# Moving normalisation, rotation and the output bias to GpSimd, and a PSUM copy to ScalarE, in a fused transformer block

### What is the reference?

```python
def attn_a(x, Wq, bq, Wk, bk, Wv, bv, Wo, bo):
    q = (x @ Wq + bq).reshape(B, T, H, D).transpose(0, 2, 1, 3)
    k = x @ Wk + bk
    v = x @ Wv + bv
    q = apply_rope(q)          # turns the first half of each head
    k = apply_rope(k)
    att = einsum('bhqd,bkd->bhqk', q, k) / sqrt(D)
    att = softmax(where(causal, att, -inf))
    out = einsum('bhqk,bkd->bhqd', att, v)
    return out.reshape(B, T, C) @ Wo + bo

x = x + attn_a(layernorm(x), ...)
x = x + ffn(layernorm(x), ...)       # gates, then attention with 16 experts
x = x + attn_b(layernorm(x), ...)    # linear recurrence
x = x + ffn(layernorm(x), ...)
```

### Which lines change?

In the first stage groups 1, 2 and 3 are normalised and rotated by GpSimd, in the place of VectorE; group 0 stays. In the second stage the normalisation of groups 0, 3 and 2 moves as well. The product with Wo is copied from PSUM by ScalarE without the bias, and GpSimd adds the bias to X and then the product, where VectorE added the bias in the copy and GpSimd the sum. `STEP_WORK` and the plan of the maxima are unchanged.

```diff
--- before.py
+++ after.py
@@ -240,6 +240,10 @@
 SIDE = side_plan()
 
 
+def normalised_by_pool(stage, g):
+    return (stage, g) in ((STAGE_A, 1), (STAGE_A, 2), (STAGE_A, 3), (STAGE_F0, 0), (STAGE_F0, 3), (STAGE_F0, 2))
+
+
 def misc_order():
 
     def of_step(chain, at, step):
@@ -627,6 +631,33 @@
                 a, b = GT * g, GT * g + GT
                 pool.wait_ge(var_ready, NORM.n(stage, g) + 1)
                 pool.tensor_tensor(rstd[:, a:b], var_eps[:, a:b], minus_half[:, 0:GT], ALU.pow).then_inc(rstd_ready, 1)
+                if normalised_by_pool(stage, g):
+                    normalise(stage, g)
+
+            def normalise(stage, g):
+                n = NORM.n(stage, g)
+                pool.wait_ge(rstd_ready, n + 1)
+                if n >= 2:
+                    pool.wait_ge(misc_ready, MISC.n("xT", *NORM.keys[n - 2]) + 1)
+                for t in range(GT * g, GT * g + GT):
+                    last = pool.tensor_scalar(xn[:, GT * (n % 2) + t - GT * g, :], X[:, t, :], mean_var[:, t, 0:1],
+                                              rstd[:, t:t + 1], ALU.subtract, ALU.mult)
+                last.then_inc(xn_ready, 1)
+
+            def rotate(g):
+                pool.wait_ge(proj_copied, 2 * (g + 1))
+                a, b = GT * g, GT * g + GT
+                qk = qkv[:, :, 0:D + HD].rearrange("p t (h d) -> p t h d", d=HD)
+                q2 = HH // 2
+                hs = [P, GT, H + 1, q2]
+                c = cos_t[:, a:b, :].rearrange("p t (o d) -> p t o d", o=1)
+                sn = sin_t[:, a:b, :].rearrange("p t (o d) -> p t o d", o=1)
+                pool.tensor_tensor(turn_c[:, :, :, :], qk[:, :, :, 0:HH], c.broadcast_to([P, GT, H + 1, HH]), ALU.mult)
+                pool.tensor_tensor(turn_s[:, :, :, 0:q2], qk[:, :, :, q2:HH], sn[:, :, :, 0:q2].broadcast_to(hs), ALU.mult)
+                after(pool.tensor_tensor(turn_s[:, :, :, q2:HH], qk[:, :, :, 0:q2],
+                                         sn[:, :, :, q2:HH].broadcast_to(hs), ALU.mult))
+                pool.tensor_copy(v_ones[:, a:b, 0:HD], qkv[:, :, D + HD:D + 2 * HD])
+                after(pool.tensor_tensor(qk[:, :, :, 0:HH], turn_c[:, :, :, :], turn_s[:, :, :, :], ALU.add))
 
             def inverse_norm(layer, g):
 
@@ -655,7 +686,6 @@
             pool.dma_start(w_b[:, :], B_mat).then_inc(b_loaded, 16)
             pool.dma_start(w_c[:, :], C_mat).then_inc(b_loaded, 16)
             pool.dma_start(w_p[:, :], W_fromP).then_inc(b_loaded, 16)
-            inverse_std(STAGE_A, 1)
 
             pool.iota(expert_no[:, :], pattern=[[1, E]], base=0, channel_multiplier=0,
                       allow_small_or_imprecise_dtypes=True).then_inc(consts, 1)
@@ -715,7 +745,7 @@
             for place in places():
                 for chain, at, step in SIDE.get(place, ()):
                     if chain == "prep" and step == 5:
-                        pool.wait_ge(turned, at[0] + 1)
+                        rotate(*at)
                         split_keys(*at)
                         split_queries(*at)
                     elif chain == "split":
@@ -725,8 +755,11 @@
                         pool.tensor_tensor(sim_sq[:, :], sim_sq[:, :], minus_half[:, :], ALU.pow).then_inc(sim_pow, 1)
                     elif chain == "finish" and step == 3:
                         pool.wait_ge(wo_copied, AT[at[0]] + 1)
+                        if AT[at[0]] == 0:
+                            pool.wait_ge(tab_loaded, 16 * 3)
+                        after(pool.tensor_tensor(X[:, at[0], :], X[:, at[0], :], b_o[:, :], ALU.add))
                         pool.tensor_tensor(X[:, at[0], :], X[:, at[0], :], wo_out[:, :], ALU.add).then_inc(x_new, 1)
-                    elif step == 0 and chain in ("prep", "gate", "scan") and (chain, at) != ("prep", (1,)):
+                    elif step == 0 and chain in ("prep", "gate", "scan"):
                         inverse_std(FFN_STAGE[at[0]] if chain == "gate" else STAGE_B if chain == "scan" else STAGE_A, at[-1])
                     elif chain == "gate" and step == 1:
                         inverse_norm(*at)
@@ -795,6 +828,11 @@
                     sums_copy(i)
                 elif step == 2:
                     attT_copy(i)
+                elif step == 3:
+                    take("wo", i)
+                    if AT[i]:
+                        act.wait_ge(x_new, AT[i])
+                    act.activation(wo_out[:, :], misc[:, 0:D], ACT.Copy).then_inc(wo_copied, 1)
 
             def gate(layer, g, step):
                 n = nth(layer, g)
@@ -1353,11 +1391,11 @@
                 a, b = GT * g, GT * g + GT
                 if step == 0:
                     moments(STAGE_A, g)
-                elif step == 1:
+                elif step == 1 and not normalised_by_pool(STAGE_A, g):
                     normalise(STAGE_A, g)
                 elif step in (3, 4):
                     add_bias(g, step - 3)
-                    if step == 4:
+                    if step == 4 and g == 0:
                         dve.wait_ge(proj_copied, 2 * (g + 1))
                         rotate(g)
                 elif step == 5 and g == 0:
@@ -1448,11 +1486,6 @@
                                                  den[:, :, c].rearrange("p a (r o) -> p a r o", o=1)
                                                  .broadcast_to([P, HB, HALVES, HD]), ALU.mult)
                     last.then_inc(att_ready, 1)
-                elif step == 2:
-                    take("wo", i)
-                    if AT[i]:
-                        dve.wait_ge(x_new, AT[i])
-                    dve.tensor_tensor(wo_out[:, :], misc[:, 0:D], b_o[:, :], ALU.add).then_inc(wo_copied, 1)
 
 
             for g in range(NG):
@@ -1554,7 +1587,8 @@
                 if step == 0:
                     moments(stage, g)
                 elif step == 1:
-                    normalise(stage, g)
+                    if not normalised_by_pool(stage, g):
+                        normalise(stage, g)
                     dve.wait_ge(xn_ready, NORM.n(stage, g) + 1)
                     for t in range(a, b):
                         row = xn[:, GT * (NORM.n(stage, g) % 2) + t - a, :]
```

### What does the profiler show before the change?

How to read it: one execution, slowest core, us unless ns; L and a number is a source line. 1 busy time by engine, 2 the same in 40 slices (tenths; PEclk the granted TensorE clock), 3 DMA queues, 4 the chain that set the end, 5 groups by cost and what they waited for, 6 DMA issues and landing times.

```text
span 1213.7 us, 17415 instructions
## 1 busy us (share of the span) xinstructions
PE 1059.7 (87%) x5970; PEld 602.1 (50%) x5970; DVE 812.1 (67%) x2063; ACT 625.0 (51%) x1274; POOL 207.2 (17%) x302
## 2 busy tenths in 40 slices
PE   3888888888999988978999988898879899889996
PEld 2532232222222222326777765655556677667764
DVE  5677779989988887726666455665576766455443
ACT  1354456566788877862333256545424333255544
POOL 3022123511000000001000033413130000043333
PEclk9997789989999999988999989999989999999999
DMA  4000001100001000002333100010012233000000
GB/s 132 1 1 1 1 2 35 36 2 2 1 1 53 1 1 2 1 16 90 123 122 121 36 1 1 1 54 1 2 52 89 104 123 121 18 1 10 9 9 10
DMA packets 18232, 42.06 MB, mean 35 GB/s; under 512 B 3008, under 2 KB 7664, under 8 KB 18144
## 3 DMA queue, kind: packets, MB, share of 16 engines
q1 hardware_dynamic: 16160, 39.98, 9.8%
q10 hardware_dynamic: 1696, 0.56, 0.2%
q0 software_dynamic: 288, 0.41, 0.2%
HBM read 39.57 MB, written 1.31 MB: 34 GB/s over the span
## 4 chain that ended last, share of the span: by engine, by line
PE 64%; DVE 21%; ACT 8%; issue 5%; POOL 2%; DMA 0%; ACTq 0%; POOLq 0%; DVEq 0%
PE psum L1184 21%; PE psum L1064 10%; DVE m_part L1424 9%; PE psum L1262 6%; PE psum L1045 6%; PE psum L1016 5%; PE psum L1217 4%; PE psum L967 4%; PE psum L1252 3%; DVE fm L1645 2%; ACT o_sb L908 2%; ACT probs L783 2%; DVE xn L1339 1%; PE psum L1023 1%; DVE stats L1326 1%
## 5 line engine op out<-in xcount | busy, mean ns | idle before, releaser
L1424 DVE TENSOR_REDUCE m_part<-psum 128x1 f32<-128x384 f32 (+4 forms) x620 | 346.8, 617 | 68.3 <-PE psum L1016 51.7
L783 ACT ACTIVATE probs<-psum 128x512 f32<-128x512 f32 x544 | 293.7, 602 | 147.2 <-PE psum L1045 116.6
L1016 PE MATMUL psum<-kT,after_q 56*128 56x128 bf16 (+3 forms) x832 | 194.3, 330 | 28.6 <-DVE m_part L1424 24.3
L1045 PE MATMUL psum<-after_q,kT 59*128 59x512 bf16 x544 | 176.4, 403 | 19.2 <-ACT probs L783 17.5
L884 ACT ACTIVATE xs_halves<-after_a 128x512 fp32r<-128x512 f32 x128 | 80.9, 632 | 158.5 <-DVE after_a L1539 85.6
L1064 PE MATMUL psum<-probs,v_ones 128*32 128x512 f32 x1088 | 155.2, 645 | 0.0
L1262 PE MATMUL psum<-w_expert_o,aoT 128*128 128x512 f32 x384 | 122.4, 434 | 23.2 <-ACT after_q L924 8.6
L1548 DVE TENSOR_TENSOR xs_halves<-after_a,xs_halves 128x512 fp32r<-128x512 f32 x128 | 89.1, 696 | 72.5 <-ACT xs_halves L884 72.5
L1184 PE MATMUL psum<-xs_halves,w_expert_q 128*128 128x512 f32 x384 | 116.6, 413 | 21.1 <-ACT xs_halves L884 16.5
L1045 PEld LDWEIGHTS psum<-after_q,kT 59*128 59x128 bf16 x544 | 42.0, 95 | 158.3 <-ACT probs L783 110.8
L681 POOL TENSOR_TENSOR qkv<-o_sb,v_ones 128x512 f32<-128x512 f32 x32 | 41.1, 1285 | 449.8 <-ACT v_ones L908 449.8
(11 more groups left out here) (215 smaller groups left out, 1200.1 us busy)
## 6 DMA issues: line engine op xcount, KB each, us to landing
rb<-rw_rows SPq DMA_DIRECT2D x43, 512.0 KB, 3.6
turn<-rw_rows SPq DMA_DIRECT2D x21, 512.0 KB, 3.7
X<-in_L_attn_a_x_dram SPq DMA_DIRECT2D x4, 256.0 KB, 6.5
out_dram<-X SPq DMA_DIRECT2D x4, 256.0 KB, 2.3
rw_rows<-rwT ACTq DMA_DIRECT2D x8, 32.0 KB, 1.6
sq_junk<-in_L_attn_b_W_U_dram POOLq DMA_DIRECT2D x1, 128.0 KB, 3.4
w_v<-in_L_attn_b_W_V_dram POOLq DMA_DIRECT2D x1, 128.0 KB, 6.0
w_qkv<-in_L_attn_a_Wq_dram ACTq DMA_DIRECT2D x1, 64.0 KB, 2.9
```

What stands on the lines that cost most here:

```text
L783: act.activation(probs[:, n % P_RING, :], st_bank(n), ACT.Exp, scale=SCALE_A).then_inc(probs_ready, 1)
L1016: last = pe.matmul(mx_bank(n)[:, w * a:w * a + w], qT[lo:lo + QK_ROWS, AT[i] % Q_RING, P * (j0 + a):P * (j0 + a) + P], kT[lo:lo + QK_ROWS, ...
L1045: last = pe.matmul(st_bank(n), kT[lo:lo + ST_ROWS, P * j:P * j + P], qT[lo:lo + ST_ROWS, AT[i] % Q_RING, w * x:w * x + w], start=True, sto ...
L1424: dve.tensor_reduce(m_part[:, j0:j0 + nj, r, piece], mx_bank(n)[:, 0:nj * nk * P].rearrange("p (a b) -> p a b", a=nj), AX_X, ALU.max).then ...
```

### How fast was the old version?

| | |
|---|---|
| median of 3 runs | 1214.9 us (1211.93 to 1216.16) |
| profiled execution | 1215.51 us, span 1213.7 us |
| TensorE matmuls busy | 1059.7 us (87%) |
| VectorE busy | 812.1 us (67%) |
| ScalarE busy | 625.0 us (51%) |
| GpSimd busy | 207.2 us (17%) |
| chain that ended last | PE 64%, DVE 21%, ACT 8%, issue 5%, POOL 2% |

### What happened to the run time?

The kernel now needs 0.6% more time.

The changed kernel took 1216.65 us (median of 20 runs, 1210.44 to 1225.97) against 1211.96 us before (20 runs, 1201.31 to 1216.16). The ratio is 1.006, 95% interval 1.0036 to 1.0085: slower by 0.6%. The profiled execution took 1222.55 us with a span of 1220.7 us.

The account below looks back on a forecast made before the run. TensorE and VectorE were taken to share the bound from 60 to about 500 us. Of 18 us leaving VectorE (8.4, 5.0 and 4.6), 0.3 counted, about 5 us off, with nothing for GpSimd: 1210 us, range 1201 to 1219.

Parts of the forecast that it names:

- I count nothing for GpSimd: GpSimd's slower normalisations (1.8 us a group instead of 1.4) and rotations (about 1 us longer) were given no cost in the total.
- it has the room: ScalarE, busy 86.1 of 120 us in the densest stretch, was to take about 4.5 us of copies.
- 0.3 of 4.6 us: Product with Wo: 16 copies of 0.287 us leave VectorE, 4.6 us, with 0.3 of VectorE's saved time counted as gain.
- the steps that use them come slots later: Normalisations and rotations on GpSimd start at once, not behind queued maxima, and their results are needed only slots later.
- The second step: VectorE, first and second stage: 8.4 us normalisations, 5.0 us rotations and 4.6 us copies leave, 18 us; 0.3 counted, about 5 us.
- Its share of the chain: VectorE's row maxima hold 19.5% of the chain of waits from 60 to 130 us; VectorE releases last in a quarter to a third.
- The counter-case: Late GpSimd or ScalarE results before TensorE's in-order queue: 16 rows and six groups cost 12 us against 5, 1222 us; slower 0.15.

### Why was the prediction wrong?

The prediction had the change 5 us faster, 1210 us, from the 1214.9 us of the first three runs. Measured over 20 runs each, it went from 1211.96 to 1216.65 us.

**The main cause.** The change is slower through one of its three parts, the path of the product with Wo: ScalarE copies it from PSUM where VectorE did, and GpSimd makes two additions to X where it made one. That part alone made the kernel before slower by 0.65% (interval 0.35 to 0.96%), about what the whole change costs (0.60%, 0.36 to 0.85%). With that part alone undone, the changed kernel was level with the kernel before: 1208.62 us, ratio 0.9991 (0.9963 to 1.0019).

**Where it acts.** The copy starts later, as ScalarE has exponentials in its queue, and then GpSimd adds twice per row, 0.46 us each. In two places of the first stage (which walks 544 slots, one block of scores each) this meets something that had no slack.

1. After row 6 GpSimd splits expert weights. Pushed back by 0.86 us (0.33 by the later copy, 0.53 by the second addition), a subtraction of 1.27 us covers a step of VectorE that computes the shift of a row. VectorE's step takes 1.10 us where it took 0.24, and ends when GpSimd's ends. TensorE waits 1.2 us for the next maximum where it waited 0.3, and its clock falls to half. Slots 112 to 120 take 11.64 us instead of 9.31, and 11.67 us in the changed kernel.
2. The X of row 9 opens the next stage for group 2 one slot after the row is finished. It comes 1.0 us later, 0.44 by the copy and 0.54 by the second addition. VectorE waits 1.0 us for it, TensorE 1.4 us where it was 0.5, and the clock falls again. Slots 504 to 512 take 8.16 us instead of 5.52, and 8.58 us in the changed kernel.

With rows 6 and 9 alone back on the old path both stretches took 9.33 and 5.53 us, and the ratio of that kernel was 1.0025 (1.0000 to 1.0051) where it had been 1.0065. The two places are shown, in the trace and by taking them out. How the loss divides between the copy and the second addition is read from the traces, and no run moved only one of them.

That the two places are all of the cost is not shown. What the other 14 rows do is open, and so are 2 us between slots 120 and 160, which stayed with rows 6 and 9 put back (44.70 us against 42.53). The second place need not last, either: in the trace of the changed kernel the lag behind the kernel before was 8.68 us at slot 504, 12.29 us at the first of the second stage's scaled tiles and 8.40 us at the seventeenth, so what it had lost there was made good at the border of the stages. With the Wo path alone the lag was 3.19, 7.88 and 3.94 us at the same points.

**The rule for the first place.** The step of VectorE ended 0.05 us after GpSimd's subtraction (199.35 and 199.30 us). In the kernel before, where it began 0.19 us before the subtraction's end, it ended 0.05 us after it as well (199.80 and 199.75 us). "Who interferes with whom" in the page "SBUF — State Buffer" of the Trainium skill says that VectorE and GpSimd share one pair of SBUF ports, that a `tensor_scalar` or copy of VectorE in a 2-port mode needs that pair, and that whoever comes second waits for the whole instruction of the other. By that rule, the trace agrees. The page says as well that `tensor_reduce` never contends on this chip, and the maxima took 617 ns on the mean before and after.

**The step that failed: "I count nothing for GpSimd".** The prediction's list of GpSimd's work had the normalisations and the rotations, and left out the second addition to X for each row; of ScalarE it said that it has the room for the copies. For the Wo path that left only a gain, 0.3 of 4.6 us, 1.4 us. Measured alone, this path cost 0.65%, about 8 us. The prediction looked at mean slack ("the steps that use them come slots later") and not at the row with the least: about 0.3 to 0.4 us of a later copy and half a microsecond of a second addition acted once as a shift of GpSimd's queue against VectorE's, and once in front of a reader one slot away.

The 1.8 us that it took for a group normalised on GpSimd came from the time of an addition (0.458 us a tile); it was 3.1 us, four tiles of 0.793 us that overlap a little. That miss cost little: at the opening of group 2, with the normalisations alone moved, VectorE stood 2.3 us for the rows, slots 504 to 512 took 5.53 us, as before, and the next eight 7.29 us instead of 7.00.

**The second step: the worth of VectorE's time.** The prediction took 18 us off VectorE and counted 0.3 of them, 5 us. VectorE's busy time fell by only 9.7 us. One reason is that its instructions overlap: a group of four normalised tiles takes 1.10 us and not 4 x 0.349 = 1.40. Nothing came back that can be seen. Normalisations and rotations on GpSimd together, 13.4 of the 18 us by that sum, gave 0.9991 (0.9963 to 1.0019), and the normalisations alone 0.9984 (0.9954 to 1.0014). The gain forecast for them, 0.3 of 13.4 us, is a ratio of 0.9967, at the edge of the first interval: it is not seen, and not excluded. For the Wo copies one stretch shows that their worth was nothing. Between slots 160 and 416 the kernel before took 186.73 us (251.38 to 438.11), and with five of the rows copied by ScalarE 186.72 us (254.43 to 441.15). Over 178 us of it, VectorE's busy time (the third figure behind the length) and its wait for TensorE's next block were, before and with the copies moved:

```profile
262.00:440.00 178.00, 164.71 (x1218) 49.11 (x1215) 159.17 (x321) 139.33 (x265) 8.37 (x12) 1.00 0.03 10
```

```profile
DVE m_part L1424 <- PE psum L1016: 16.8, 44, 1.2
```

```profile
265.05:443.05 178.00, 164.59 (x1218) 49.12 (x1215) 158.13 (x316) 140.00 (x270) 10.57 (x17) 1.00 0.03 10
```

```profile
DVE m_part L1462 <- PE psum L1054: 18.3, 50, 1.2
```

1.0 us less work became 1.5 us more waiting. VectorE is busy 89% there, but where the copies stood it ran out of blocks: in four of the five rows the copy of 0.29 us became 0.26 to 0.27 us of standing idle, and the next maximum began no earlier (at 354.51 us before and at 357.56 us with the copies moved for one of them, the 3.05 us by which this trace was behind anyway). Its share of the chain told how much of the chain goes through the maxima, not that the small copies beside them were on it.

**The counter-case.** It put a loss at 1222 us by a cost of 0.4 us for each of 16 rows, through GpSimd or through ScalarE's copy queued behind an exponential, and 1 us for each of six normalised groups. The direction and the size were near. Of the mechanism the delay was right: the copy does come 0.3 to 0.4 us late in the two places. The cost for each row and each group was not: over 187 us with five moved rows the difference was 0.01 us, and the six groups alone made the kernel no slower (0.9984, 0.9954 to 1.0014).

**The clock.** A wait of a microsecond does not end with itself. In both places the granted clock was 1.00 before, and 0.85 and 0.72 with the Wo path alone moved, and of the 2.33 and 2.64 us lost 0.9 us (1.10 less 0.24) and 1.0 us are the wait itself. The second number is measured: in a trace with the new path in which the clock stayed full, slots 504 to 512 took 6.49 us against 5.52. The rest goes with the clock: in the first place the eight multiplications with the values (128x512) took 1.07 us before and 1.93 us in the changed kernel.

### What carries over to other kernels?

Before moving work to an idle engine, look for the consumer with the least slack, not at the mean: here one row of 16 had its X read in the next slot. Then ask what the moved work stands behind in its new queue, what stands behind it, and which instructions of VectorE those meet once they are half a microsecond to a microsecond later. An engine that was busy 89% of a stretch gave back nothing here, as its wait for another engine grew by as much as its work shrank.

### What did the runs show of the hardware?

- GpSimd's `tensor_scalar` with two per-row operands takes 0.793 us for 128x128 float32, and its `tensor_tensor` (an addition) 0.46 us; VectorE takes 0.349 us for the first. The addition is no measure for the other.
- An instruction of VectorE on 16 columns took 1.10 us beside one of GpSimd that had begun 0.22 us earlier, and ended 0.05 us after it; with GpSimd's 1.08 us ahead it took 0.24 us, and 0.20 to 0.21 us away from any.
- With a wait of TensorE of 1.2 to 1.4 us its clock fell from full (2.4 GHz) to half (1.2 GHz) in both places in the trace with the Wo path alone and in that of the changed kernel; with normalisation back on VectorE it fell in the first place only (0.69 over slots 112 to 120) and stayed at 1.00 in the second. With waits of 0.3 to 0.5 us in the same places it stayed at 1.00.
- The granted clock of a trace read 1.00 from 40 to 57 us in one trace and 0.51 in another, with the same matmuls taking the same time (14.54 and 14.68 us busy).
